# The query and key stack of a relative-attention kernel: seven lanes on 112 partitions instead of eight on 128

**Trace summary.** One profiled execution on the slowest core, in us unless ns is written; L12 is line 12 of the kernel. 1 busy time (PEld: TensorE's weight loads), 2 busy tenths in 40 slices (PEclk: granted clock), 3 DMA queues, 4 the chain that ended last, 5 costly groups with the idle time before them and its releaser, 6 DMA issues. The chain is left out here.

```text
span 4788.6 us, 91808 instructions
## 1 busy us (share of the span) xinstructions
PE 4517.5 (94%) x29903; PEld 3237.0 (68%) x30332; DVE 3480.8 (73%) x9120; ACT 2667.8 (56%) x5083; POOL 1838.5 (38%) x4431
## 2 busy tenths in 40 slices
PE   6999999699999999999999999999999998887899
PEld 5777777467777777777777777777777775774566
DVE  3333333288888889889889888888898886887511
ACT  1222222267777777777777777777777774441121
POOL 1222222244444444444444444444444443330032
PEclk9999999799999999999999999999999999887699
DMA  5888888899999999999999999999999996663033
GB/s 166 281 279 280 279 280 275 260 401 392 394 397 392 393 395 393 397 395 396 394 392 395 395 394 392 394 393 394 394 394 392 394 386 208 209 212 105 10 93 83
DMA packets 610804, 1540.36 MB, mean 322 GB/s; under 512 B 50723, under 2 KB 270291, under 8 KB 544723
## 3 DMA queue, kind: packets, MB, share of 16 engines
q1 hardware_dynamic: 601430, 1523.26, 85.5%
q0 software_dynamic: 6144, 8.52, 1.0%
q10 hardware_dynamic: 2816, 3.41, 0.3%
HBM read 753.82 MB, written 781.21 MB: 321 GB/s over the span
## 5 line engine op out<-in xcount | busy, mean ns | idle before, releaser
L984 ACT ACTIVATE a_probsT<-a_ps_m_t 128x512 f32<-128x512 f32 x2048 | 1228.8, 607 | 826.3 <-PE a_ps_m_t L924 826.3
L1046 DVE CUSTOM_DVE_ANT_1 a_scored<-a_ps_m_s,a_bias 128x512 f32<-128x512 f32 x2048 | 1399.1, 683 | 297.7 <-PE a_ps_m_s L915 285.0
L924 PE MATMUL a_ps_m_t<-a_ident,a_scored 128*128 128x128 f32 x8192 | 1256.9, 276 | 0.5 <-ACT a_probsT L984 0.5
L924 PEld LDWEIGHTS a_ps_m_t<-a_ident,a_scored 128*128 128x128 f32 x8192 | 934.9, 141 | 433.0 <-DVE a_scored L1053 431.0
L978 ACT ACTIVATE a_skew_in<-a_ps_m_tab 128x512 f32<-128x512 f32 x2048 | 1128.3, 618 | 62.5 <-PE a_ps_m_tab L901 37.4
L1053 DVE TENSOR_SCALAR a_scored<-a_scored,a_top_of 128x512 f32<-128x512 f32 x2048 | 1027.9, 522 | 0.0
L870 POOL TENSOR_SCALAR_AFFINE_SELECT a_bias<-a_bias 128x128 f32<-128x128 f32 (+2 forms) x2560 | 967.1, 404 | 35.1
L861 POOL COPY a_bias<-a_high 128x128 f32<-128x128 f32 (+1 forms) x1024 | 363.7, 384 | 1563.3 <-DMA a_bias<-d_skew 1563.3
L915 PE MATMUL a_ps_m_s<-a_ident,a_bias 128*128 128x128 f32 x5120 | 895.1, 273 | 21.6 <-ACT a_skew_in L978 0.2
L915 PEld LDWEIGHTS a_ps_m_s<-a_ident,a_bias 128*128 128x128 f32 x5120 | 689.4, 141 | 177.9 <-issue 1.2
L901 PE MATMUL a_ps_m_tab<-a_tabs,a_stack 128*128 128x256 bf16 x4096 | 709.5, 276 | 71.8 <-DMA a_ident<-in_ident 30.4
(11 more groups left out here) (196 smaller groups left out, 3662.1 us busy)
## 6 DMA issues: line engine op xcount, KB each, us to landing
d_skew<-a_skew_in SPq DMA_DIRECT2D x512, 1024.0 KB, 8.2
a_bias<-d_skew SPq DMA_DIRECT2D x512, 896.0 KB, 9.3
a_stack<-d_stack SPq DMA_DIRECT2D x256, 512.0 KB, 10.0
p_xt<-in_xT SPq DMA_DIRECT2D x31, 2048.0 KB, 10.5
d_stack<-p_extra SPq DMA_DIRECT2D x64, 512.0 KB, 3.2
d_ctx<-a_ctx_sb SPq DMA_DIRECT2D x128, 256.0 KB, 8.6
d_stack<-p_part_q SPq DMA_DIRECT2D x64, 384.0 KB, 3.1
d_stack<-p_part_k SPq DMA_DIRECT2D x64, 384.0 KB, 3.6
```

Of the source, the lines that this page charges most:

```text
L924: mm = pe.transpose(m_t[:, k % 2, t * P:(t + 1) * P], scored[:, hh % SCORED, t, k * P:(k + 1) * P], ident[:])
L984: nc.scalar.activation(turned_at(hh // GH, hh % GH, k), m_t[:, k % 2], ACT.Exp, scale=SCALE).then_inc(turned, 1)
L1046: nc.vector.tensor_tensor_reduce(split(scored[:, hh % SCORED, t]), split(m_s[:, t % 2]), extra, 1.0, -3.0e38, ALU.add, ALU.max, top_of[:, ...
```

**Starting point.**

| what | value |
|---|---|
| time, median of 3 runs | 4792.78 us (4787.7 to 4802.41) |
| time of the profiled execution | 4790.41 us |
| its span in the profile | 4788.6 us |
| mean granted TensorE clock, share of full speed | 0.965 |
| busy: TensorE matmul | 4517.5 us (94%) |
| busy: VectorE | 3480.8 us (73%) |
| busy: ScalarE | 2667.8 us (56%) |
| busy: GpSimd | 1838.5 us (38%) |
| moved by DMA | 1540.36 MB, mean 322 GB/s |

**Task.**

```python
h = einsum('bhid,oi,od->bho', x, weighted_sum, weight)
q, k, v = heads(layernorm(h) @ Wq + bq), heads(... @ Wk + bk), heads(... @ Wv + bv)
scores = einsum('bhqd,bhkd->bhqk', q, k) / scale
c2p = take_along_axis(einsum('bhqd,hpd->bhqp', q, pos_k), rel + SPAN) / scale
p2c = swapaxes(take_along_axis(einsum('bhkd,hpd->bhkp', k, pos_q), -rel + SPAN)) / scale
probs = softmax(scores + c2p + p2c)
h = h + (probs @ v) @ Wo + bo
h = h + experts(layernorm(h))      # 8 experts, top 512 tokens of each
```

**Patch.** The number of lanes goes from P // HD = 8 to SLOTS + 1 = 7. `d_stack` loses its eighth lane, the store of the constant lane from `extra` carries one lane instead of two, and the memset of the zero lane goes. In attention, `stack` and `tabs` have 112 partitions instead of 128; lane and element are laid out as before, with a step of seven. The matmuls that read them contract over 112 rows. The stores of the context are as before.

```diff
@@ -51,7 +51,8 @@
-LANES = P // HD
+LANES = SLOTS + 1
+STACKED = LANES * HD
@@ -166,7 +167,7 @@
     extra = sb("extra", [P, LANES - SLOTS, SW], BF16)
-    extra_set, extra_zero = sem("p_extra_set"), sem("p_extra_zero")
+    extra_set = sem("p_extra_set")
@@ -249,8 +250,6 @@
-                nc.gpsimd.memset(extra[:, 1:], 0.0).then_inc(extra_zero, 1)
-                pool.wait_ge(extra_zero, 1)
@@ -397,7 +396,6 @@
             sp.wait_ge(extra_set, 1)
-            sp.wait_ge(extra_zero, 1)
@@ -693,8 +691,8 @@
-    tabs = sb("tabs", [P, 2, NH, TW], BF16)
-    stack = sb("stack", [P, SR, SH, SW], BF16)
+    tabs = sb("tabs", [STACKED, 2, NH, TW], BF16)
+    stack = sb("stack", [STACKED, SR, SH, SW], BF16)
@@ -746,7 +744,7 @@
-            eng.dma_start(tabs[j::LANES, w], d_tab[w, part].rearrange("(h d) x -> d h x", d=HD)
+            eng.dma_start(tabs[j:STACKED:LANES, w], d_tab[w, part].rearrange("(h d) x -> d h x", d=HD)
```

**Forecast.** The prediction took compute (TensorE, VectorE, ScalarE) to bound attention, with a little slack in DMA. Projection counted 0 and part of the fill's wait 4 us: 4792.8 minus 4, about 4788 us, range 4771 to 4802.

**After the run.** Slower: a run takes 0.93% more time than it did.

The change makes the kernel slower: 4837.31 us in the median (4828.98 to 4842.57, four runs) against 4792.47 us for the kernel before (4787.7 to 4802.41, four runs), ratio 1.0093 with a 95% interval of 1.0076 to 1.011. The span of the profiled execution grew from 4788.6 to 4830.5 us.

A forecast was written before the change was run, and what follows sets the result against it.

The forecast's parts named there:

- The sum: Whole kernel: 4792.8 us minus 4 us from the fill's wait in attention, about 4788 us.
- 1.4%: Attention: share of DMA bytes saved, 32 KB of about 2,330 KB a head.
- The case on the other side: Attention: 112 partitions spread worse over the DMA path, slack gone, 51 us more, 4844 us; chance of slower 0.07.
- Compute sets the head, and DMA has a little slack: Attention: TensorE, VectorE and ScalarE pace the 5.91 us head; select ends about 1 us before the next fill.
- What can be won is part of the fill's wait, at most 18 us; I take 4: Attention: VectorE's fill waits 5.9 us per 1000 over 3.03 ms; gain at most 18 us, 4 us taken.
- Every head grows by 0.1 us: Attention, slower case: with the slack gone, 512 heads times 0.1 us add 51 us, giving 4844 us.
- over 1 us later: Attention, slower case: the table read, 9.3 us before the change, comes over 1 us later.
- Matmuls unchanged: Attention: matmuls keep their columns, so durations stay unchanged with 112 rows instead of 128.
- Projection 0: Projection: the extra store shrinks from 512 to 256 KB a batch, nothing on TensorE waits for it; gain 0.
- some tenths of a us: Ahead of attention: the store and load there add some tenths of a us.

**Why the prediction was wrong.**

The prediction was 4788 us, range 4771 to 4802; the kernel took 4837.31 us.

**The main cause.** The stack load fills 112 partitions instead of 128, and in that shape it costs the DMA engines more time than the larger load did. In the changed kernel attention takes 3068.8 us instead of 3026.7. With this load alone put into the kernel before, attention took 3075.4 us, and the whole kernel 4859.73 us, of which 17.4 us are a memset that this run had to add ahead of the first load. With a 128-partition load put back into the changed kernel, the time was 4792.36 us, that of before (ratio 1.0, 0.999 to 1.0011).

By packets: of those of 2048 bytes in 2800 us of attention, about 15,100 before and 15,000 after belong to the context store (118 and 117 stores of 128 packets). In a run of the kernel before whose stack loads took seven eighths of each row (1792 bytes), the 2048-byte packets are only the context store's, and one takes 87.7 ns. Taking that off leaves 87.1 ns for a packet of the stack load before and 107.7 ns after, an estimate that takes the context store's packets as unchanged. So a load of 256 packets took about 22.3 us of DMA engine time, and one of 224 packets takes about 24.1 us: 8% more for 12.5% fewer bytes. Even with the mean of all 2048-byte packets, 103.2 ns, it would be 23.1 us, more than before. The 8192-byte packets of the table write that run beside it went from 319.4 to 325.4 ns. Spread over 16 DMA engines (an estimate), the load's extra 1.8 us for two heads is 0.06 us a head, about 29 us in 512 heads, and 6.0 ns more on each of the 128 packets of a table write is 0.05 us a head, about 25 us. Together that is more than attention lost, as it would be if the slack of DMA hid a part; how much it hid was not measured.

Not all of the 42.1 us that attention lost comes from the load. With the 128-partition load put back, attention still took 3033.3 us, 6.6 more than before. The median head there and in the changed kernel is 5.927 us, while it is 5.914 to 5.916 in the kernel before and in the two kernels made from it, which all have eight lanes and 128-row matmuls; 512 times 0.013 is 6.7 us. Each of these is from one profile, and which part of the seven-lane kernel does it was not separated.

**The step that failed.** The sum took the load's cost from its bytes: 64 KB less per two heads, "1.4%" less DMA, hence a little less waiting. The bytes fell as forecast; the engine time of a load rose from about 22.3 to 24.1 us. The case on the other side, that 112 partitions spread worse over the DMA path and eat up the slack, was named with 4844 us and given a chance of 0.07. That is what came about, with its time 7 us too high. That its time came so near is partly luck: its 0.1 us a head was worked out from no row, and the way there was another, as told below.

**"Compute sets the head, and DMA has a little slack": right for the kernel before.** Its timeline gave about 1 us between GpSimd's last select and VectorE's fill, and heads of 5.91 us. That was one head, though: from 1100 to 3900 us the fill waited in 42 cases already, and 21 of 472 heads took over 6.1 us. With the same 64 KB saved from each load over all 128 partitions (seven eighths of each row) the time moved by only 5.3 us, not by 1.4% of attention.

**"What can be won is part of the fill's wait, at most 18 us; I take 4": right size for the bytes.** Saved in a shape that keeps 128 partitions, they brought 5.3 us by the medians, and the fill's wait fell from 5.9 to 2.1 us in 1000. The bound of 18 us was somewhat low: it came from 1000 us with few such waits, and over 2800 us the fill waited 22.4 us.

**"Every head grows by 0.1 us" and "over 1 us later": the way there was different.** The median table read came only 0.6 us later (9.3 to 9.9). The loss of 42.1 us is 0.08 us a head in the mean, but it is not spread evenly: the median head grew by 0.013 us, and the heads over 6.1 us went from 21 to 56. And the fill was not the only instruction that waited longer. From 1100 to 3900 us, before:

```profile
DVE a_bias L1031 <- POOL a_bias L870: 22.4, 42, 1.4
ACT a_skew_in L978 <- DMA d_skew<-a_skew_in: 6.8, 16, 0.6
```

and after:

```profile
DVE a_bias L1029 <- POOL a_bias L868: 43.0, 80, 1.1
ACT a_skew_in L976 <- DMA d_skew<-a_skew_in: 34.0, 52, 1.5
```

The fill's wait grew by 20.6 us. ScalarE's wait for the table write, which frees one of two halves of `skew_in`, grew by 27.2 us, more than the fill's. The prediction did not look at that wait.

**"Matmuls unchanged": right within 1 ns.** The stack product took 380 ns against 379, the table product 274 in both. The head as a whole still became 0.013 us longer, as said above.

**"Projection 0" and "some tenths of a us" ahead of attention: small, but not that small.** TensorE was busy 487.17 us of 500 in projection against 486.16, and attention began 3.9 us earlier. The kernel with the seven-lane layout and a 128-partition load began it 4.5 us earlier, and 6.6 us of longer attention took that back. The saving in projection was also misread: a batch has two stores of the constant lanes (64 stores for 32 batches, 512 KB each), so it went from 1024 to 512 KB a batch, not from 512 to 256. The waits of the trace show none of TensorE for these stores, so the slip changes nothing in the sum.

**Why a packet is slower in this shape** was not isolated. Not bytes: the 448 KB load over 128 partitions has normal packets (75.8 ns for 1792 bytes). Probably not the number of DMA engines either: from 1100 to 3900 us the trace has 21,695 packets of 4 bytes for 1,357 DMAs before and 21,414 for 1,339 after, 16 for each DMA in both, which fits 16 engines for each load. The Trainium skill, page "DMA: Bandwidth & Descriptors", section "The descriptor swizzle", says that in a transfer over 128 partitions each DMA engine writes the partitions of one SBUF port. The same page of the Trainium skill, section "Why a DMA increments its semaphore by 16 and not by 1", takes as the number of engines the largest number up to 16 that divides the slowest dimension of both sides. 16 divides 112, and the count of 16 above agrees. With seven partitions to an engine, engines might no longer each have a port for themselves, and might meet others at it. 57.4% of the 2048-byte packets still at 84 ns and a quarter at 122 ns or more would fit such meetings, but no run here shows the ports, and a transfer over fewer partitions with each engine kept to one port was not tried: this stays open. The page "SBUF — State Buffer" of the Trainium skill, section "The DMA setup-cost knee", has the rule to use 128 partitions for transfers limited by DMA; the runs agree with it in a kernel whose DMA share in attention is 1.01: 4837.31 us with 112 partitions and 4792.36 us with 128 put back, in the same kernel but for 16 rows of padding in `d_stack`.

**What to carry to other kernels.**

Before trimming a tile from 128 partitions to fewer to save DMA bytes, ask what the transfer costs the DMA engines in that shape, not how many bytes it has. If the engines are busy all the time, keep the transfer on 128 partitions, even with rows that nobody reads, and save bytes along the row instead. The runs show this for 112 partitions against 128 and for no other number. Where compute sets the pace and DMA follows closely, fewer bytes bring almost nothing while a slightly slower DMA costs at once: look at every buffer whose release hangs on a DMA, writes too, and not only at the read that has the longest wait.

**What the runs showed of the hardware that was not expected.**

- A 448 KB load over 112 partitions took about 24.1 us of DMA engine time, a 512 KB load over 128 partitions about 22.3 us, and a 448 KB load over 128 partitions 19.4 us (256 packets of 75.8 ns).
- With the 112-partition load the other packets were slower too. Of the 8192-byte writes, 77.4% took 309 ns in the kernel before and 78.2% with the 128-partition load put back, but 37.2% in the changed kernel and 36.7% with the 112-partition load alone. The total rate went from 394 to 379 GB/s, with the DMA share at 1.01 and 1.02.
- A DMA share of 1.01 did not mean that DMA set the time: with 12.5% of the stack load's bytes saved over all 128 partitions the share stayed at 1.01, and the kernel moved by 5.3 us.
- Most packets of a size take the same time, until the load's shape changes: before, 94.9% of the 2048-byte packets took 84 ns; after, 57.4% did, most of the others took between 100 and 175 ns, and 5.2% took 162 ns or more.
